# Graph attention and router FFN: Wq times Wk in split parts, the second pair of token tiles loaded and turned earlier, two first score units together

## The diff under test

- ScalarE copies Wq and Wk into rounded parts, GpSimd makes the rest of Wq and VectorE the rest of Wk. A is then the sum of three rounds of four fp32r matmuls (rounded by rounded, rest by rounded, rounded by rest), both halves of A in each round, each half in a PSUM bank of its own. The turn of the first two token tiles stands between the first and the second round.
- The load of the second pair of token tiles is issued right behind that of Wk, without the wait for Wq.
- The turn of the second pair stands between the two halves of the first half block of queries, and not ahead of it.
- Scores of units 0 and 1 are made together: both units on the first 256 queries, then both on the second 256.
- On VectorE and ScalarE the order of the preamble's pieces follows: the rest of A stands ahead of the norm of tiles 2 and 3, ScalarE's `xn_high(0)` ahead of `prep_hi(1)`, and the statistics of tile 6 ahead of `prep_lo(1)`.

```diff
--- before.py
+++ after.py
@@ -145,6 +145,8 @@
             return (x1[:, 0], x1[:, 1], xhat[:])[p % 3]
 
         wqk = [slot(i).rearrange("p (k d) -> p k d", k=KC) for i in (12, 14)]
+
+        wqk_hi, wqk_lo = ([s[:, i].rearrange("p (k d) -> p k d", k=KC) for i in range(2)] for s in (pT_hi, pT_lo))
         norm_scratch = rest[:].rearrange("p t e -> p (t e)")
         stats = norm_scratch[:, 0:6 * TILES]
         mean1, rstd1, tmp1, tmp2, shift1 = (norm_scratch[:, (6 + i) * TILES:(7 + i) * TILES] for i in range(5))
@@ -187,7 +189,7 @@
         qr_ps = bank("qr_ps", 2)
         attn_ps = [attn2_ps[:, k * W:(k + 1) * W] for k in range(KC)]
         q_ps, route_ps = (qr_ps[:, i * W:(i + 1) * W] for i in range(2))
-        a_ps = q_ps.rearrange("p (k b) -> p k b", k=KC)
+        a_ps = qr_ps[:].rearrange("p (k w) -> p k w", k=KC)[:, :, 0:B]
         rT_ps = route_ps.rearrange("p (k b) -> p k b", k=KC)
         hidden_ps = [score_ps[0][:], score_ps[1][:], max_ps[:], shift_ps[:]]
         y_ps = attn_ps
@@ -196,7 +198,7 @@
         def prep_ps(u):
 
             if u < 2:
-                ps = (route_ps, shift_ps[:])[u]
+                ps = (max_ps[:], shift_ps[:])[u]
             else:
                 ps = attn_ps[u % 2] if u < 8 else (route_ps, q_ps)[u % 2]
             return ps.rearrange("p (k b) -> p k b", k=KC)
@@ -221,6 +223,9 @@
         ones_column = sem("ones_column")
         wv_column = sem("wv_column")
         wv_moved = sem("wv_moved")
+        wqk_hi_out = sem("wqk_hi_out")
+        wq_split = sem("wq_split")
+        wk_split = sem("wk_split")
         a_ready = sem("a_ready")
         a_hi_out = sem("a_hi_out")
         a_split = sem("a_split")
@@ -378,9 +383,9 @@
             load_x(0)
             sp.dma_start(wqk[0], Wq.rearrange("(k p) d -> p k d", p=P)).then_inc(wqk_in[0], 16)
             sp.dma_start(wqk[1], Wk.rearrange("(k p) d -> p k d", p=P)).then_inc(wqk_in[1], 16)
+            load_x(1)
 
             sp.wait_ge(wqk_in[0], 16)
-            load_x(1)
             load_x(2)
             load_edges(0, 0)
             for i in range(3, 6):
@@ -590,6 +595,9 @@
                 pool.wait_ge(first_var_made, p + 1)
                 pair = slice(2 * p, 2 * p + 2)
                 g.tensor_tensor(rstd1[:, pair], first_var[:, pair], minus_half[:, pair], ALU.pow).then_inc(first_rstd_made, 1)
+                if p == 0:
+                    pool.wait_ge(wqk_hi_out, 1)
+                    g.tensor_tensor(wqk_lo[0], wqk[0], wqk_hi[0], ALU.subtract).then_inc(wq_split, 1)
             group_norm(0)
             xn_rest(0)
             group_norm(1)
@@ -644,11 +652,13 @@
                 pe.matmul(out_ps, lhs[0], rhs[1], start=False, stop=False)
                 return pe.matmul(out_ps, lhs[1], rhs[0], start=False, stop=stop)
 
-            def product_a(m):
-                for k in range(KC):
-                    mm = pe.matmul(a_ps[:, m], wqk[0][:, k, m * P:(m + 1) * P], wqk[1][:, k],
-                                   start=(k == 0), stop=(k == KC - 1))
-                mm.then_inc(a_ready, 1)
+            def product_a(q_part, k_part, start=False, stop=False):
+                for m in range(KC):
+                    for k in range(KC):
+                        mm = pe.matmul(a_ps[:, m], q_part[:, k, m * P:(m + 1) * P], k_part[:, k],
+                                       start=start and k == 0, stop=stop and k == KC - 1)
+                if stop:
+                    mm.then_inc(a_ready, 1)
 
             def prep_turn(u):
                 if u < 2:
@@ -663,7 +673,7 @@
                         mm = pe.transpose(prep_ps(u)[:, k, i * P:(i + 1) * P], xn(u)[:, i, k * P:(k + 1) * P], ident[:])
                 mm.then_inc(xn_turned, 1)
 
-            def query_part(blk, part):
+            def query_part(blk, part, between=None):
 
                 whole = blk == 0 or blk == WIDE // 2
                 n = B if whole else Q
@@ -674,12 +684,14 @@
                     for k in range(KC):
                         mm = split_product(out[:, i * n:(i + 1) * n], (a_hi[:, k, m * P:(m + 1) * P], a_lo[:, k, m * P:(m + 1) * P]),
                                            (xnT_hi[:, k, cols], xnT_lo[:, k, cols]), k == 0, k == KC - 1)
+                    if i == 0 and between is not None:
+                        prep_turn(between)
                 mm.then_inc(q_ready, 1)
 
             def first_queries(part):
                 pe.wait_ge(a_split, 1)
                 pe.wait_ge(xnT_split, part + 1)
-                query_part(0, part)
+                query_part(0, part, between=1 if part == 0 else None)
 
             def queries(b, part):
 
@@ -699,16 +711,6 @@
                 if b < 2:
                     at_least(pe, xnT_split, s // 2 + 1)
                 at_least(pe, masked, s - 1)
-                if s == 0:
-
-                    for i in range(2):
-                        pe.wait_ge(q_split, i + 1)
-                        cols = slice(i * B, (i + 1) * B)
-                        for k in range(KC):
-                            mm = split_product(score_ps[0][:, cols], (xnT_hi[:, k, 0:P], xnT_lo[:, k, 0:P]),
-                                               (q_wide(0)[0][:, k, cols], q_wide(0)[1][:, k, cols]), k == 0, k == KC - 1)
-                    mm.then_inc(scores_ready, 1)
-                    return
                 n = W // len(key_tiles(s))
                 parts = q_wide(b // 2) if b < WIDE else q_narrow[0]
                 for i, m in enumerate(key_tiles(s)):
@@ -717,6 +719,19 @@
                         mm = split_product(score_ps[s % 2][:, i * n:(i + 1) * n], (xnT_hi[:, k, keys], xnT_lo[:, k, keys]),
                                            (parts[0][:, k], parts[1][:, k]), k == 0, k == KC - 1)
                 mm.then_inc(scores_ready, 1)
+
+            def first_scores():
+
+                for i in range(2):
+                    pe.wait_ge(q_split, i + 1)
+                    cols = slice(i * B, (i + 1) * B)
+                    for s in range(2):
+                        keys = slice(s * P, (s + 1) * P)
+                        for k in range(KC):
+                            mm = split_product(score_ps[s][:, cols], (xnT_hi[:, k, keys], xnT_lo[:, k, keys]),
+                                               (q_wide(0)[0][:, k, cols], q_wide(0)[1][:, k, cols]), k == 0, k == KC - 1)
+                        if i == 1:
+                            mm.then_inc(scores_ready, 1)
 
             def turn_max(b):
                 pe.wait_ge(block_max_ready, b + 1)
@@ -831,12 +846,13 @@
                 mm.then_inc(hidden_ready, 1)
 
             pe.wait_ge(consts_made, 5)
-            for i in range(2):
-                pe.wait_ge(wqk_in[i], 16)
-            product_a(0)
+            pe.wait_ge(wqk_hi_out, 2)
+            product_a(wqk_hi[0], wqk_hi[1], start=True)
             prep_turn(0)
-            product_a(1)
-            prep_turn(1)
+            pe.wait_ge(wq_split, 1)
+            product_a(wqk_lo[0], wqk_hi[1])
+            pe.wait_ge(wk_split, 1)
+            product_a(wqk_hi[0], wqk_lo[1], stop=True)
             first_queries(0)
             first_queries(1)
 
@@ -848,7 +864,9 @@
                 if boundary:
                     values(s - DEPTH)
                     turn_max(b - 1)
-                if s < ALL:
+                if s == 0:
+                    first_scores()
+                if 2 <= s < ALL:
                     scores(s)
                 if s % 2 == 1 and 2 + s // 2 < UNITS:
                     prep_turn(2 + s // 2)
@@ -979,11 +997,14 @@
                     dst, src = q_narrow[0][0], ps.rearrange("p (k b) -> p k b", k=KC)
                 copy(dst, src).then_inc(q_hi_out, 1)
 
+            for i in range(2):
+                act.wait_ge(wqk_in[i], 16)
+                copy(wqk_hi[i], wqk[i]).then_inc(wqk_hi_out, 1)
             prep_hi(0)
-            act.wait_ge(a_ready, KC)
+            act.wait_ge(a_ready, 1)
             a.activation(a_hi[:], a_ps, ACT.Copy, scale=TINY).then_inc(a_hi_out, 1)
+            xn_high(0)
             prep_hi(1)
-            xn_high(0)
             query_hi(0, 0)
             xn_high(1)
             query_hi(0, 1)
@@ -1273,18 +1294,19 @@
             statistics(1)
             first_stats(0)
             first_norm(0)
+            dve.wait_ge(wqk_hi_out, 2)
+            lo(wqk_lo[1], wqk[1], wqk_hi[1]).then_inc(wk_split, 1)
             statistics(2)
             statistics(3)
+            prep_lo(0)
             first_stats(1)
-            prep_lo(0)
-            first_norm(1)
             dve.wait_ge(a_hi_out, 1)
             v.scalar_tensor_tensor(out=a_lo[:], in0=a_ps, scalar=TINY, in1=a_hi[:], op0=ALU.mult, op1=ALU.subtract) \
                 .then_inc(a_split, 1)
-            statistics(4)
-            statistics(5)
+            first_norm(1)
+            for m in range(4, 7):
+                statistics(m)
             prep_lo(1)
-            statistics(6)
             statistics(7)
             query_lo(0, 0)
```

## The computation

```python
def gnn(neuron_states, adjacency, Wq, Wk, Wv):
    q = neuron_states @ Wq.T
    k = neuron_states @ Wk.T
    v = neuron_states @ Wv.T
    mask = adjacency.T
    scores = jnp.where(mask, q @ k.T, NEG)
    attn = jax.nn.softmax(scores, axis=1)
    attn = jnp.where(mask, attn, 0.0)
    return attn @ v
# x is (3327, 256), adj (3327, 3327); the weights are 256 x 256
x = x + gnn(layernorm(x), adj, Wq, Wk, Wv)
x = x + ffn(layernorm(x))        # top 2 of 64 experts' gates, one shared FFN of 1024, gelu
```

## Baseline

| what | us |
|---|---|
| time, median of 3 executions | 708.39 (708.24 to 708.78) |
| time of the profiled execution | 708.6 |
| its span in the trace | 706.8 |
| TensorE busy in the span | 694.7 (98%), granted clock 1.00 |
| VectorE, ScalarE, GpSimd busy | 507.3 (72%), 341.4 (48%), 342.2 (48%) |
| load of Wq issued, load of Wk issued | at 1.22, at 1.72 |
| first matmul of A, released by the load of Wk | at 5.29 |
| second x load issued, first statistics of it start | at 3.98, at 6.82 |
| 24 split matmuls of 256 columns of the first queries (fp32r) | from 11.31 to 14.52 |
| one GpSimd subtraction of 128x512 (pT_lo, mean) | 1.304 |

### Profiler output for the unedited kernel

The page is one execution under the profiler, slowest core; times in us unless marked ns, Lnnn a source line. Parts: engine busy times, 40 slices in busy tenths (PEclk is TensorE's granted clock), DMA queues, the critical chain, the costliest instruction groups (busy, mean ns, idle before and its releaser), DMA issues.

```text
span 706.8 us, 11437 instructions
## 1 busy us (share of the span) xinstructions
PE 694.7 (98%) x4062; PEld 604.4 (86%) x4062; DVE 507.3 (72%) x961; ACT 341.4 (48%) x636; POOL 342.2 (48%) x334
## 2 busy tenths in 40 slices
PE   6989999999999999999999999999999999999998
PEld 5768888888888888888888888888989999999998
DVE  5996766767686688778778787777888554574745
ACT  3666353444443444443434434434466955565552
POOL 3858485745747365762748457474675400000000
PEclk9999999999999999999999999999999999999999
DMA  8101111120112102111111201122032722222111
GB/s 272 33 27 34 53 34 30 34 91 19 31 48 76 46 20 75 34 45 45 45 51 34 90 19 46 33 75 76 16 119 90 269 90 90 75 91 75 61 45 46
DMA packets 32073, 45.70 MB, mean 65 GB/s; under 512 B 3984, under 2 KB 17040, under 8 KB 32016
## 3 DMA queue, kind: packets, MB, share of 16 engines
q1 hardware_dynamic: 32016, 44.97, 20.0%
HBM read 31.33 MB, written 13.63 MB: 64 GB/s over the span
## 4 chain that ended last, share of the span: by engine, by line
PE 89%; DVE 5%; issue 2%; POOL 2%; ACT 1%; DMA 0%; SPq 0%; DVEq 0%; POOLq 0%
PE attn_ps L643 14%; PE attn_ps L644 13%; PE attn_ps L645 13%; PE score_ps L643 12%; PE score_ps L645 12%; PE score_ps L644 12%; DVE ring L1195 1%; POOL pT_lo L580 1%; PE max_ps L643 1%; PE max_ps L645 1%; PE max_ps L644 1%; PE shift_ps L643 1%; PE shift_ps L645 1%; PE shift_ps L644 1%; PE qr_ps L796 1%
## 5 line engine op out<-in xcount | busy, mean ns | idle before, releaser
L580 POOL TENSOR_TENSOR pT_lo<-ring,pT_hi 128x512 fp32r<-128x512 f32 x163 | 211.5, 1304 | 197.0 <-ACT ring L1004 196.9
L1003 ACT ACTIVATE pT_hi<-ring 128x512 fp32r<-128x512 f32 x169 | 106.2, 628 | 242.4 <-DVE ring L1309 221.8
L1195 DVE SCALAR_TENSOR_TENSOR ring<-edges_sb,score_ps 128x512 f32<-128x512 uint8 x169 | 115.7, 685 | 107.1 <-PE score_ps L645 98.1
L643 PE MATMUL score_ps<-qT_hi,xnT_hi 128*128 128x512 f32 (+1 forms) x470 | 167.8, 357 | 1.0 <-DVE ring L1195 0.5
L645 PE MATMUL score_ps<-qT_hi,xnT_lo 128*128 128x512 f32 (+1 forms) x470 | 166.0, 353 | 0.0
L644 PE MATMUL score_ps<-qT_lo,xnT_hi 128*128 128x512 f32 (+1 forms) x470 | 165.6, 352 | 0.0
L643 PE MATMUL attn_ps<-pT_hi,xn_hi 128*128 128x512 f32 (+1 forms) x364 | 141.9, 390 | 1.7 <-POOL pT_lo L580 1.6
L644 PE MATMUL attn_ps<-pT_lo,xn_hi 128*128 128x512 f32 (+1 forms) x364 | 136.8, 376 | 0.0
L645 PE MATMUL attn_ps<-pT_hi,xn_lo 128*128 128x512 f32 (+1 forms) x364 | 136.6, 375 | 0.0
L1004 ACT ACTIVATE ring<-ring 128x512 f32<-128x512 f32 x169 | 104.0, 615 | 0.0
L643 PEld LDWEIGHTS score_ps<-qT_hi,xnT_hi 128*128 128x128 f32 x470 | 88.3, 188 | 15.0 <-issue 1.6
(11 more groups left out here) (209 smaller groups left out, 1038.2 us busy)
## 6 DMA issues: line engine op xcount, KB each, us to landing
edges_sb<-in_edges SPq DMA_DIRECT2D x26, 256.0 KB, 2.7
xhatT_out<-r_sb SPq DMA_DIRECT2D x26, 256.0 KB, 2.3
edges_sb<-in_edges SPq DMA_DIRECT2D x13, 320.0 KB, 2.9
x<-in_x SPq DMA_DIRECT2D x13, 256.0 KB, 2.8
x_out<-x SPq DMA_DIRECT2D x13, 256.0 KB, 2.0
qT_hi<-xhatT_out SPq DMA_DIRECT2D x13, 256.0 KB, 2.7
qT_lo<-xhatT_out SPq DMA_DIRECT2D x13, 256.0 KB, 3.0
ring<-x_out SPq DMA_DIRECT2D x13, 256.0 KB, 5.2
```

Source lines behind the costliest of these rows:

```text
L580: g.tensor_tensor(pT_lo[:, h % 3], slot(h), pT_hi[:, h % 3], ALU.subtract).then_inc(probs_split, 1)
L643: pe.matmul(out_ps, lhs[0], rhs[0], start=start, stop=False)
L1003: a.activation(pT_hi[:, h % 3], slot(h), ACT.Exp, scale=1 / TINY).then_inc(exp_hi_out, 1)
L1195: v.scalar_tensor_tensor(out=slot(s), in0=edges_here, scalar=1.0, in1=score_ps[s % 2][:], op0=ALU.subtract, op1=ALU.add).then_inc(masked, 1)
```

## On the chip

Run time stayed within half a per cent, up by 0.34%.

| | before | after |
|---|---|---|
| time, median (7 executions each) | 708.59 us (708.24 to 708.93) | 710.94 us (710.09 to 711.84) |
| profiled execution: time, span | 708.6, 706.8 us | 710.09, 708.3 us |
| start of unit 0's mask in the trace | 17.02 us | 18.59 us |

The ratio is 1.0034, 95% interval 1.0025 to 1.0043: the changed kernel is slower by a third of a per cent. Two things are to be explained: the traced execution, the quickest of the seven, has a span 1.5 us longer, and the median lies another 0.85 us above it.

A forecast was written before the change was run, and what follows sets the result against it. The start of unit 0's mask, at 17.02 us, was taken as the bound, with VectorE setting the pace behind it. A's 1.2 us gain, mostly given back, left 0.4: 708.4 - 0.4 = 708.0 us, range 707.2 to 708.9.

The forecast's parts named there:

- the chain up to unit 0's mask: First 17 us: Wk, A, its parts, first queries, their parts and scores lead to unit 0's mask, to start 0.4 us earlier.
- a shift of that mask is carried to the end: From unit 0's mask on: VectorE sets the pace and carries the 0.4 us won through.
- unit 1's earlier scores give nothing: Behind unit 0's mask: unit 1's scores end a microsecond earlier, but VectorE is the limit there, so no gain.
- The step that failed first: Making A: twelve matmuls of about 0.13 us, 1.6 in all, replace fp32 groups of 2.05 and 1.91; a_hi done at 9.0.
- The second step: First queries: their second half waits for the rest of the second pair's tokens, there near 13.0 us.
- the rest of A was thought to be there at 10.0: VectorE, end of A: a_lo ends near 10.0 and not at 11.25, 1.2 us won, most of it given back.
- The third step: Second half of queries to unit 0's mask: matmuls end near 14.4, scores complete about 0.8 us behind 15.8, mask near 16.6.
- ways to the other side: Preamble: second x load delays Wk by 0.7 us, or tiles 2 and 3's norm comes later; then 708.8; slower given 0.04.

## Afterwards

### Why the prediction was wrong

The prediction was that the preamble would shorten by 0.4 us, to 708.0 us in a range of 707.2 to 708.9; the kernel went from 708.59 to 710.94 us.

**The main cause is that the new order put the second pair of tiles behind A, and that A came late, in good part at half of TensorE's rate.** The change put the pair's aggregates and its norm on VectorE behind the rest of the first turned tokens and behind the rest of A, and its turn on TensorE behind half of the first queries, which need A. What had run beside A (before: rest of A done at 11.25 us, the pair's turn from 10.24 on) now runs after it (11.48, and 12.33). The second half of the queries needs the pair's tokens. In the trace of the changed kernel it waits for their rest and starts at 14.43 us where it started at 12.87 without a wait, and the first mask starts at 18.59 and not at 17.02.

Two edits of the changed kernel, alone and together, measure the two parts. One puts the pair back in its old places; the other gives TensorE 12 extra matmuls ahead of A, so that its rate rises earlier. The medians, less that of the kernel before in the same series:

| | no extra matmuls | 12 extra matmuls |
|---|---|---|
| order of the change | +2.35 us (710.94; ratio 1.0034, 1.0025 to 1.0043) | +0.67 us (709.05; 1.0012, 1.0003 to 1.0021) |
| old order | +0.63 us (709.35; 1.0010, 0.9997 to 1.0023) | +0.09 us (708.47; 1.0002, 0.9993 to 1.0011) |

Either edit takes away 1.7 us of the 2.35. The order costs 1.7 us where A is late and 0.6 where it is early; the late rise costs 1.7 with the new order and 0.5 with the old. Neither is the cause alone. The 0.63 us that stay with the old order alone are within their interval of nothing, and what they are made of was not tested. With the split of Wq and Wk alone, in the old order, the kernel took 708.63 us against 708.72: there the pair's turn runs beside A, a_hi is made 0.08 us earlier than before though A's first two rounds run at half rate, and the mask starts at 16.89.

**What held.** The kernel is bound, where the change acts, by the chain up to unit 0's mask, and a shift of that mask is carried to the end: by VectorE at first (14.68 of 15.00 us busy up to 46.5 us), by TensorE later (15.00 of 15.00 from 60 us on). From the mask to the end of the span it is 689.8 us before, 689.7 after, and 689.6 to 689.8 in the traces of four of the six kernels made for the experiments; in the other two it was 690.8 (order back alone; the microsecond went between units 42 and 96) and 688.7 (12 extra matmuls alone), and the cause of those is not known. It also held that unit 1's earlier scores give nothing: its mask starts 1.26 us behind unit 0's and not 1.38.

**The step that failed first: twelve matmuls at 0.13 us each, 1.6 us in all, in place of 3.96 us of fp32 ones.** The rate was taken from the first queries at 11.3 us, but A's first rounds run at half of that. Those two took 1.0 us each, at 415 ns a matmul and 0.213 us from start to start; the third took 0.7, since the rate rose as it began, and its later three matmuls took 280 ns. The fp32 matmuls that were removed had been timed at half rate as well: the turn beside them started its matmuls 0.213 us apart, where a later one starts them 0.11 apart. So a slow old price was compared with a quick new one. From the start of the first round to a_hi it is 3.46 us where 2.5 was reckoned; with the 12 extra matmuls ahead it was 2.17, the rounds took about 0.6 us each, a_hi was done at 9.50 (10.76 in the changed kernel, 9.0 predicted) and the time fell from 710.94 to 709.05. The granted clock in the profile's rows says 1.00 in every stretch; 256 columns in 0.213 us are 1.2 GHz, in 0.115 us they are near 2.4, so here the durations tell the level and the column does not. The Trainium skill, TensorE: Matmul & The Clock Gate, "Part 1: The HAM clock gate", has two levels, 1.2 GHz after idleness and 2.4 GHz after sustained work, and warns that the moment of the change differs from run to run. The traces agree on both: the rate rose at about 9.4 us in the changed kernel's trace, at 15.9 us with the second pair's order put back, and at 15.0 us with the early load put back; and after the same work it rose at 4.8, 5.7 and 7.9 us in three traces with extra matmuls.

**The second step: the second pair's tokens are there near 13.0 us.** Their rest started at 13.60, was done at 14.29, and the second half of the queries started at 14.43. The order was seen and its price put at about nothing, because the rest of A was thought to be there at 10.0 and was there at 11.48. Even with the rate risen early, by 12 extra matmuls, the second half started at 13.40 and the mask at 17.53, still 0.5 us behind the kernel before and not 0.4 ahead of it.

**The third step gave the forecast its sign: 3.6 us from there to the mask, 13.0 to 16.6.** That stretch was 12.87 to 17.02 in the kernel before, 4.15 us, and 4.16 in the changed one. The twelve matmuls of the second half were given 1.4 us and take 1.65; from the rest of those queries to the mask 0.8 was given, and it is 1.14. With its own 13.0 and the stretch of before the mask comes at 17.15, 0.1 us later than it was: there was no gain in the forecast, even with A on time.

**Two smaller ones.** Wk was copied from 5.93 us and not from 5.3: in the five kernels with the early load that copy started at 5.86 to 6.20, in the two that split Wk without it at 5.35 and 5.56. The prediction named that delay, and a later norm of the second pair, as its ways to the other side, at 708.8 us for either. With that load put back the kernel took 710.58 us against 710.94, a difference that the intervals (1.0016 to 1.0034, and 1.0025 to 1.0043) leave open, and that is in any case not the 2.35 us. And VectorE's norm of the first pair took 1.67 us and not 0.73, while GpSimd's new subtraction ran from 5.68 to 6.94. By instruction, in the changed kernel (ns min/median/max):

```profile
L1186 DVE TENSOR_SCALAR x<-ring,best,rest x4: 400/407/1350, 5.7 to 11.7; 128x256 f32<-128x256 f32 x4
```

One of the four, the one from 5.74, took 1,350 ns and ended at 7.1, just behind GpSimd's. The Trainium skill, SBUF — State Buffer, "SBUF: two separate sides", says that VectorE and GpSimd share a pair of ports as an exclusive lock, held for a whole instruction, which concerns VectorE's instructions in a 2-port mode or with two SBUF inputs. The trace fits that, with 0.94 us of standstill; in which mode this instruction ran no run shows. It did not decide the outcome: the kernel with the split alone has the same standstill (1.68 us) and starts its mask at 16.89.

**The median above the traced execution.** The changed kernel ranges over 1.75 us where the kernel before ranged over 0.7 (but over 1.5 and 2.0 us, one execution of 712.8 aside, in two longer series). The traces of the kernel with the order put back and of the one with the load put back fell on long executions (711.75 and 711.08 us). In them the rate rose only at 15.9 and 15.0 us, so that most of the first queries ran at half rate: in the first of them the 24 matmuls took 4.9 us and not 3.2. That this is also what lengthened the changed kernel's own long executions is likely but not shown, as none of them was traced. For it speaks that with TensorE kept at work ahead of A, and the order back, eleven executions lay between 707.89 and 708.67; against it, that with the extra matmuls alone they still ranged from 708.06 to 709.94. What sets the moment of the rise is open. The gaps that the change leaves in TensorE's work do not explain it by themselves: in the trace of the kernel before, with TensorE at work without a gap from 5.29 to 9.9 us, matmuls still started 0.213 us apart at 10.94, and in the changed kernel's trace, with TensorE first at work at 6.70, the rate had risen at 9.4.

### What to carry to other kernels

Take the price of a matmul from the place where the new one will stand, by its duration in the trace: in the first 9 us of this kernel it was half as quick as later, even where the profile's clock column says 1.00. When work is moved behind another chain, the two chains add up where they ran side by side, and every delay of the first then reaches the second's reader. How much slack there was can be read beforehand: the pair's tokens were done at 12.72 us and used at 12.87, so any real move of them had to be paid. And take the stretch behind the moved piece whole from the old trace, 4.15 us here, before pricing its pieces one by one. Of the change's parts the split, which it was made of, cost nothing by itself; the order, which looked like mere bookkeeping, cost 0.6 to 1.7 us.

### What the runs showed of the hardware

- After idle time at its start TensorE ran 256-column fp32r matmuls 0.213 us apart (415 ns each), later 0.115 apart (280 ns). The moment of the change lay at 9.1 to 9.4 us in two traces of kernels with nearly the same preamble, and at 15.0 and 15.9 in two others.
- With extra matmuls from 2.05 us on without a gap it came at 4.8, 5.7 and 7.9 us in three traces, though TensorE had done the same work up to then. In all three it came before A's second round.
- An fp32 matmul of 256 columns appears as two records 0.427 us apart at the lower rate; one of fp32r is one record, 0.213 us apart at that rate.
- A VectorE instruction of 400 ns took 1,350 ns while a GpSimd subtraction of two SBUF operands ran (5.68 to 6.94 us in the changed kernel).
- With a fourth load of 256 KB issued 0.5 us behind that of Wk, the copy of Wk started at 5.86 to 6.20 us (five traces) and not at 5.35 and 5.56 (two traces, where that load waits for Wq). The first x showed no such step: 3.48 to 3.74 against 3.32 to 3.60.
